# Loading the next batch but one in two parts, head pairs 0 to 5 first

## What was changed

Keys and queries of a batch are loaded in two parts, pairs 0 to 5 (`EARLY = 6`) and pairs 6 to 9, each with semaphores of its own. In step b the first part of batch b + 2 is issued as soon as `score_b` has done pair 5 of batch b: six key DMAs, then, after the wait for the query store, three query DMAs. After the wait for all ten pairs the second part follows in the places of the old DMAs. Phase A takes its products in another order, so that products 0 to 5 use pairs 0 to 5, and waits for the second part at n = 6. The two batches that are loaded ahead of the steps are loaded by twice as many DMAs of the same total size, all in the old places.

```diff
-            def keys(c, k, blk):
+            def keys(c, k, blk, part):
+                pairs = pair_parts[part]
                 for ab in range(2):
                     r = 32 * blk + DH * ab
-                    sp.dma_start(ks[k][r:r + DH, :, ab, :].bitcast(F32),
-                                 k_dram[blk % 2, :, ab, :, c, :].rearrange("p d n -> d p n")).then_inc(ks_in, 16)
+                    sp.dma_start(ks[k][r:r + DH, pairs, ab, :].bitcast(F32),
+                                 k_dram[blk % 2, pairs, ab, :, c, :].rearrange("p d n -> d p n")).then_inc(ks_in[part], 16)
...
-            def queries(c, k):
+            def queries(c, k, part):
                 sp.wait_ge(q_stored, 16 * 2 * (c + 1))
...
                 if exists(b + 2):
+                    sp.wait_ge(b_ready, PAIRS * b + EARLY)
+                    for blk in range(3):
+                        keys(b + 2, k, blk, 0)
+                    queries(b + 2, k, 0)
                     sp.wait_ge(b_ready, PAIRS * (b + 1))
-                    keys(b + 2, k, 0)
-                    keys(b + 2, k, 1)
+                    keys(b + 2, k, 0, 1)
+                    keys(b + 2, k, 1, 1)
                 if exists(b + 1):
                     shifts(b + 1, 1 - k)
                 if exists(b + 2):
-                    queries(b + 2, k)
-                    keys(b + 2, k, 2)
+                    queries(b + 2, k, 1)
+                    keys(b + 2, k, 2, 1)
...
             for blk in range(3):
-                keys(0, 0, blk)
-            queries(0, 0)
+                for part in range(2):
+                    keys(0, 0, blk, part)
+            queries(0, 0, 0)
+            queries(0, 0, 1)
...
             for blk in range(3):
-                keys(1, 1, blk)
+                for part in range(2):
+                    keys(1, 1, blk, part)
...
-            queries(1, 1)
+            queries(1, 1, 0)
+            queries(1, 1, 1)
...
-                if n == 0:
-                    pe.wait_ge(qs_in, 16 * 3 * (c + 1))
-                    pe.wait_ge(ks_in, 16 * 6 * (c + 1))
-                t, g = n // GROUPS, n % GROUPS
+                t, g = n % QT, n // QT
+                if n in (0, EARLY):
+                    pe.wait_ge(qs_in[n // EARLY], 16 * 3 * (c + 1))
+                    pe.wait_ge(ks_in[n // EARLY], 16 * 6 * (c + 1))
```

More of the change, by code:

```diff
@@ L181, in build @@
         con_in, box_in, bias_in = (sem(n) for n in ("con_in", "box_in", "bias_in"))
-        x_in, xres_in, ks_in, vr_first_in, vr_in = (
-            sem(n) for n in ("x_in", "xres_in", "ks_in", "vr_first_in", "vr_in"))
+        x_in, xres_in, vr_first_in, vr_in = (sem(n) for n in ("x_in", "xres_in", "vr_first_in", "vr_in"))
+        ks_in, qs_in = ([sem(f"{n}{part}") for part in range(2)] for n in ("ks_in", "qs_in"))
         high, low = sem("high"), sem("low")
@@ L190, in build @@
         xh_done, xl_done = sem("xh_done"), sem("xl_done")
-        q_ready, qh_done, ql_done, q_stored, qs_in = (
-            sem(n) for n in ("q_ready", "qh_done", "ql_done", "q_stored", "qs_in"))
+        q_ready, qh_done, ql_done, q_stored = (sem(n) for n in ("q_ready", "qh_done", "ql_done", "q_stored"))
         va_ready, va_done, v_done = sem("va_ready"), sem("va_done"), sem("v_done")
@@ L223, in build @@
         wvip_h, wvip_l, wvip_raw = wkip_h, wkip_l, ctx_raw[:, :, 0:DP]
+        EARLY = 6
+        pair_parts = (slice(0, EARLY), slice(EARLY, PAIRS))
         def chunk_heads(c):
@@ L278, in _ @@
             sp.dma_start(ctx_raw[:, :, 0:DP], wv_ip).then_inc(vip_w_in, 16)
-            def keys(c, k, blk):
+            def keys(c, k, blk, part):
+                pairs = pair_parts[part]
                 for ab in range(2):
                     r = 32 * blk + DH * ab
-                    sp.dma_start(ks[k][r:r + DH, :, ab, :].bitcast(F32),
-                                 k_dram[blk % 2, :, ab, :, c, :].rearrange("p d n -> d p n")).then_inc(ks_in, 16)
+                    sp.dma_start(ks[k][r:r + DH, pairs, ab, :].bitcast(F32),
+                                 k_dram[blk % 2, pairs, ab, :, c, :].rearrange("p d n -> d p n")).then_inc(ks_in[part], 16)
             def store_queries(c, k):
-                if not (isinstance(c, int) and c < 2):
-                    sp.wait_ge(qs_in, 16 * 3 * (c - 1))
+                if c >= 2:
+                    for part in range(2):
+                        sp.wait_ge(qs_in[part], 16 * 3 * (c - 1))
                 for part, (done, tile) in enumerate(((qh_done, q_h), (ql_done, q_l))):
@@ L294, in store_queries @@
                                  tile[:].bitcast(F32)).then_inc(q_stored, 16)
-            def queries(c, k):
+            def queries(c, k, part):
                 sp.wait_ge(q_stored, 16 * 2 * (c + 1))
-                for blk, part in enumerate((0, 0, 1)):
-                    sp.dma_start(qs[k][32 * blk:32 * blk + 32, :, :].bitcast(F32),
-                                 q_dram[k, part, 0:PAIRS].rearrange("a r n -> r a n")).then_inc(qs_in, 16)
+                pairs = pair_parts[part]
+                for blk, low_half in enumerate((0, 0, 1)):
+                    sp.dma_start(qs[k][32 * blk:32 * blk + 32, pairs, :].bitcast(F32),
+                                 q_dram[k, low_half, pairs].rearrange("a r n -> r a n")).then_inc(qs_in[part], 16)
             def shifts(c, k):
@@ L359, in _ @@
             for blk in range(3):
-                keys(0, 0, blk)
-            queries(0, 0)
+                for part in range(2):
+                    keys(0, 0, blk, part)
+            queries(0, 0, 0)
+            queries(0, 0, 1)
             store_keys(0, slice(2, B))
             sp.wait_ge(zeroed, 5)
-            sp.wait_ge(ks_in, 16 * 6)
+            for part in range(2):
+                sp.wait_ge(ks_in[part], 16 * 6)
             for blk in range(3):
-                keys(1, 1, blk)
+                for part in range(2):
+                    keys(1, 1, blk, part)
             store_queries(1, 1)
             load_x(2)
-            sp.wait_ge(qs_in, 16 * 3)
+            for part in range(2):
+                sp.wait_ge(qs_in[part], 16 * 3)
             sp.wait_ge(vipn_done, 1)
-            queries(1, 1)
+            queries(1, 1, 0)
+            queries(1, 1, 1)
             sp.dma_start(vip_dram.rearrange("k b n -> (k b) n"), vipn[:]).then_inc(vipn_stored, 16)
```

## What the kernel has to compute

```
q = split_heads(x @ w_q);  k = split_heads(text @ w_k);  v = split_heads(text @ w_v)
out_text = softmax(q k^T / 4) v
out_ip   = softmax(q k_ip^T / 4 + mask_ip) v_ip
out      = (out_text + out_ip) @ w_out + b_out + x
```

## Baseline

| what | value |
|---|---|
| time before, median of 3 runs | 242.59 us (242.35 to 243.57) |
| the profiled execution's own time | 241.66 us |
| its span in the trace | 239.5 us |
| TensorE busy | 192.6 us, 80% |
| VectorE busy | 165.8 us, 69% |
| ScalarE busy | 126.8 us, 53% |
| GpSimd busy | 90.8 us, 38% |
| DMA, all from SP's queue | 37.43 MB, 58.1% of 16 engines |
| mean granted TensorE clock | 0.924 of full |

### Its profile

The page is one execution under the profiler, slowest core; times in us unless marked ns, Lnnn a source line. Parts: engine busy times, 40 slices in busy tenths (PEclk is TensorE's granted clock), DMA queues, the critical chain, the costliest instruction groups (busy, mean ns, idle before and its releaser), DMA issues.

```text
span 239.5 us, 4535 instructions
## 1 busy us (share of the span) xinstructions
PE 192.6 (80%) x1608; PEld 156.2 (65%) x1608; DVE 165.8 (69%) x375; ACT 126.8 (53%) x289; POOL 90.8 (38%) x99
## 2 busy tenths in 40 slices
PE   0799999895998209996989689699979975998962
PEld 0799999795765108776676567666667735675641
DVE  0779894557573157985988697594759784779593
ACT  4654752223691235943955684476347742757750
POOL 6020230004520780737345463742381440645320
PEclk9999999997999956999999999956997996799998
DMA  6989269974876594269629726950684384101211
GB/s 213 393 310 322 93 181 201 326 208 101 273 192 171 167 191 123 70 156 211 187 60 199 224 81 158 210 187 1 142 165 135 97 171 93 55 7 57 55 57 55
DMA packets 34101, 37.71 MB, mean 157 GB/s; under 512 B 10016, under 2 KB 31264, under 8 KB 33952
## 3 DMA queue, kind: packets, MB, share of 16 engines
q1 hardware_dynamic: 34080, 37.43, 58.1%
HBM read 25.63 MB, written 11.47 MB: 155 GB/s over the span
## 4 chain that ended last, share of the span: by engine, by line
PE 45%; DMA 28%; SPq 14%; DVE 6%; issue 4%; ACT 2%; POOL 1%; DVEq 0%; POOLq 0%
PE bank L400 19%; PE bank L469 9%; DMA q_dram<-q_l 8%; DMA ks<-k_dram 8%; PE bank L492 6%; DMA key_w<-k_dram 5%; SPq L284 4%; PE bank L533 4%; SPq L300 4%; PE bank L547 4%; SPq L307 3%; DMA key_w<-q_dram 3%; DMA vip_dram<-vipn 2%; PE bank L505 2%; DVE negmax L983 2%
## 5 line engine op out<-in xcount | busy, mean ns | idle before, releaser
L983 DVE TENSOR_REDUCE negmax<-bank 128x4 f32<-128x448 f32 x80 | 49.7, 621 | 28.8 <-PE bank L469 28.4
L773 ACT ACTIVATE raw<-bank 112x512 f32<-112x512 f32 x80 | 45.9, 600 | 17.4 <-PE bank L492 16.9
L1136 POOL TENSOR_TENSOR x_l<-x_raw,x_h 128x512 fp32r<-128x512 f32 x8 | 11.1, 1388 | 55.6 <-ACT x_h L716 55.6
L469 PE MATMUL bank<-key_w 96*128 96x240 f32 x80 | 20.1, 351 | 10.2 <-DMA key_w<-q_dram 4.4
L469 PE MATMUL bank<-ks,qs 96*128 96x240 f32 x80 | 17.7, 323 | 11.1 <-DMA ks<-k_dram 9.6
L533 PE MATMUL bank<-raw,v 112*32 112x256 f32 x320 | 23.8, 409 | 1.6 <-DVE late L1028 1.0
L469 PEld LDWEIGHTS bank<-key_w 96*128 96x128 f32 x80 | 14.5, 232 | 16.2 <-issue 7.9
L400 PE MATMUL bank<-ctx_hl,key_w 128*128 128x448 f32 x72 | 17.3, 406 | 7.2 <-DVE ctx_hl L911 7.2
L469 PEld LDWEIGHTS bank<-ks,qs 96*128 96x128 f32 x80 | 13.3, 214 | 15.2 <-issue 11.8
L547 PE MATMUL bank<-raw,con 112*32 112x256 f32 x320 | 22.9, 394 | 0.0
L1187 POOL TENSOR_TENSOR late<-late 128x256 f32<-128x256 f32 x20 | 14.6, 729 | 19.7 <-DVE late L1028 19.7
(11 more groups left out here) (102 smaller groups left out, 479.7 us busy)
## 6 DMA issues: line engine op xcount, KB each, us to landing
qs<-q_dram SPq DMA_DIRECT2D x12, 320.0 KB, 5.0
key_w<-q_dram SPq DMA_DIRECT2D x12, 320.0 KB, 5.0
x_raw<-xT SPq DMA_DIRECT2D x8, 384.0 KB, 6.4
q_dram<-q_h SPq DMA_DIRECT2D x8, 384.0 KB, 4.2
q_dram<-q_l SPq DMA_DIRECT2D x8, 384.0 KB, 2.8
late<-x SPq DMA_DIRECT2D x8, 320.0 KB, 3.4
out<-late SPq DMA_DIRECT2D x8, 320.0 KB, 5.6
ks<-k_dram SPq DMA_DIRECT2D x24, 75.0 KB, 3.1
```

Source lines behind the costliest of these rows:

```text
L469: mm = pe.matmul(a_bank[n % 2][:, 2 * KEYS * p:2 * KEYS * (p + 1)], qs[k][0:STACK, 2 * g + p, t * P:(t + 1) * P], ks[k][0:STACK, 2 * g + p ...
L773: nc.scalar.activation(probs[:, p, :], b_banks(b)[p % len(b_banks(b))][0:TEXT, :], ACT.Exp, scale=SCALE).then_inc(p_done, 1)
L983: nc.vector.tensor_reduce(negmax[:, t, :, 2 * g:2 * g + 2].rearrange("p a q -> p q a"), s[:, :, 0:TEXT].rearrange("p (q a) n -> p q a n", ...
L1136: sub = lambda o, a, b: nc.gpsimd.tensor_tensor(o, a, b, ALU.subtract)
```

## Measured

Faster: a run takes 3.9% less time than it did.

The changed kernel takes 232.83 us (median of 4 runs, 232.25 to 233.54) against 242.47 us for the kernel before on the same chip (4 runs, 241.63 to 243.57): ratio 0.9612, interval 0.9565 to 0.9659, so it is faster by 9.6 us. The forecast was 232.5 us. The profiled execution of the changed kernel took 232.25 us, with a span of 230.1 us; the span is 9.4 us shorter than that of the earlier trace rows.

What follows compares the result with a forecast made beforehand. TensorE's waits for keys and queries at batch boundaries were taken as the bound. Waits -9.9, clock -4.9 and start +4.7 sum to -10.1 us: 231.6 us profiled, 232.5 us median; own range 230 to 236, over the cases 228.5 to 240.

Steps and rivals of the forecast that it cites:

- Steps: Boundaries of batches 3 to 7: TensorE's waits for keys or queries go, 7.3 us at 3 to 6, 2.6 at 7.
- the forecast's two terms: Batches 3 to 7: 9.9 us from load waits removed and 4.9 us from TensorE's clock no longer dropping.
- The new order of the products and the second wait: Phase A: reordered products change nothing; waits at n = 6 cost nothing while the second part's loads are there.
- Margins: Steps: first part lands at 127 us, needed at 131.4 us, margin 4.4 us; shift assumed to land in 2.6 us.
- a sign that it is wrong: Prediction wrong if a wait of over a microsecond appears at n = 6 or on the shift.
- Clock: TensorE's drops behind batch 5 and 6 waits go: 3.7 plus 1.2, 4.9 us gained, bounds 0 and 4.9.
- The prediction's reason that the length does not decide: Argument for the clock-unchanged rival (237.4 us, chance 0.27): 1.69 us idle did no harm while 1.84 us did.
- Start: Batches 0 and 1: 18 added DMAs on SP make batch 2 begin 4.7 us late, ends -0.4 and 12.3.
- the step on the landings: Start: store of queries 1 lands 1.0 us sooner (0 to 3.2), `vipn` takes 0.7 us less (0 to 1.4).
- X: Lateness of the whole start, carried to step 0's query store landing: 6.4 us, bounds 2.4 and 10.1 us.
- the lower end of the start: Batch 2's lateness when all bounds fall on the low side, given as -0.4 us.
- I count nothing for the drop at batch 7: Batch 7: no gain or loss counted for its clock drop, as TensorE still waits some 2 us for VectorE.

Runs made afterwards that it cites:

- Both parts, but late: The changed kernel with both load parts issued only after all ten pairs are done, against the kernel before: 237.48 us, ratio 0.973.

## Looking back

### Why the prediction was right

**Steps.** Forecast: -7.3 us at batches 3 to 6 and -2.6 us at batch 7. Shown: no load wait is left. At batches 3 and 4 the distance of first products fell by 1.69 us (22.44 to 20.75) and by 1.67 us (20.90 to 19.23), at batch 5 by 1.81 us (21.04 to 19.23), against waits of 2.03, 1.69 and 1.84 us. At batch 6, where wait and clock can't be told apart in one distance, 5.30 us (24.54 to 19.24) stand against 1.76 + 3.7 = 5.46 us. From batch 6's first product to the first read of A of batch 7 it was 22.38 us and is 18.85 us: 3.5 us against the 2.6 + 1.2 = 3.8 us of the sum. All five together are 14.0 us, and the forecast's two terms are 14.8. The second profiles of both kernels give 13.15 us for the same way, batch 2's first product to batch 7's first read of A (109.97 us before, 96.82 us changed). The new order of the products and the second wait cost nothing, as forecast: a step without its wait was 20.90 - 1.69 = 19.21 us before, and is 19.23 us. The forecast put the end of the load waits down to the early issue. "Both parts, but late" shows that the cut alone ends them, since the first part then leaves ahead of the shift, and that the early issue keeps the shift from becoming late in their place.

**Margins.** The first part was to land 4.4 us ahead of its need. The last query load leaves at 126.02 us and took 3.3 us to land (median of three, by the DMA issues of 119 to 132 us), so it is there at 129.3 us for a product at 133.69 us: 4.4 us. That the figure is the same is luck, since the parts of it did not hold one by one: the six key loads took 4.21 us to issue instead of 2.7, since one of them took 1.60 us, and the smaller query loads landed sooner than the 4.8 us of the earlier trace rows. The second shift DMA, 2.6 us assumed, took 2.60 us at batch 2. The prediction named a wait of over a microsecond on the shift as a sign that it is wrong; the 8.87 us ahead of batch 2 are such a wait, but its own sum for the start had batch 2 wait for the shift, so the sign was put too widely. At batches 3 to 7 the longest is 0.75 us.

**Clock.** Forecast: 4.9 us back, as the drops follow the waits. The granted clock of 1.00 from 112 to 190 us in two profiles of the changed kernel shows that they are gone, and the filled waits show, in one profile, that they hung on the idle time: with the waits kept and the clock held, the stretch from batch 3's first product to batch 7's first read of A took 84.50 us (114.01 to 198.51) instead of 88.86 us, 4.4 us less. The rest, where the drop at batch 7 was filled too, took 37.19 instead of 38.44 us, and batch 3 had begun 1.81 us later for a reason ahead of the edit: -4.4 - 1.2 + 1.8 = -3.8 us, the difference of the spans (239.5 to 235.7). The forecast took its two drops from one execution; in its second profile the kernel before lost its clock behind other boundaries, with nearly the same time, 242.5 us against 241.66 us. The prediction's reason that the length does not decide, no harm from 1.69 us and harm from 1.84 us, does not show it, as the harmless wait is the shorter; the 2.03 us ahead of batch 3, in the same row, do.

**Start.** This is the term that was mis-sized: 4.7 us late at batch 2, and 2.6 us measured, 3.95 us less the 1.35 us that the two profiles differ by ahead of the change. The issues on SP were right: the store of queries 1 is 8.1 - 1.35 = 6.7 us later, as forecast. What failed is the step on the landings. The store of queries 1 was to land 1.0 us sooner and landed 2.3 us sooner (3.50 instead of 5.84 us), and `vipn`'s 0.7 us were 1.8 us (3.61 instead of 5.38 us). The second profiles agree: 3.50 instead of 6.77 us, and 3.55 instead of 5.44 us. So X came to about 3.9 us instead of 6.4 us: step 0's store landed at 86.53 us against 81.28 us before, 5.25 less 1.35. A reading of it, which no run tests, is that a part of the time that the store had waited behind the loads is now spent while SP still issues them. The 2.6 us hang on one pair of profiles: from the high store of queries 0 to batch 2's first product it is 57.78 and 59.40 us in two of the kernel before, 60.38 and 61.40 us in two of the changed one, so 1.0 to 3.6 us, all of it under the forecast's 4.7. A slip besides: the lower end of the start was given as -0.4 us, but the prediction's own terms, X of 2.4 us less 1.7, make 0.7 us. The Trainium skill, "DMA: Bandwidth & Descriptors", Issuing engines are not separate DMA queues, calls a sequencer's time to issue usually small beside the DMA itself. Here one issue is about 0.5 us and a small load lands in 2.6 us, and 18 more issues in a row did cost, so the measurement doesn't bear that out for this queue of small loads.

**Batch 7.** "I count nothing for the drop at batch 7": the stretch from the first read of A to the end is 39.09 us against 38.44 us, 0.65 us lost. In the second profiles of both kernels it is 41.28 us against 38.66 us, 2.6 us lost, so the changed kernel can lose more at that drop than the one before, and nothing was too little. Why it differs between executions is open. What the drop is worth can be read where it is filled: 4.2 us of 41.09 us.

**Sum.** By the two traces: +3.95 us at batch 2, -14.0 us for the five boundaries, +0.65 us behind, which makes -9.4 us, the difference of the spans (239.5 to 230.1). Forecast: +4.7 - 9.9 - 4.9 = -10.1 us. The steps brought 0.8 us less than the sum and the start cost 2.1 us less; 1.35 us of the execution's own start and 0.65 us at the end went the other way. So the mechanism held, but that the span comes within 0.7 us and the median within 0.4 us of the forecast is partly luck: these four differences of 0.65 to 2.1 us nearly cancel.

Open is why the drop falls behind 1.75 us at one boundary and not behind 2.03 us at another, what the early issue gives in time beside the cut alone, and how the cut at 6 compares with 8.

### What to carry to other kernels

A boundary of under 2 us between steps costs more than its length where TensorE's clock falls behind it: read the granted clock of the stretch behind the wait before you price it, and take a second profile of the same kernel, since the boundary that pays can move. Cutting a load in two, with the first part ahead of what used to stand between, takes such a wait away, and issuing that part as soon as its part of the buffer has been read leaves room for the rest. But look who stands next in the queue (here the shift) and what the added issues do where nothing hides them (here the first two batches, which can stay whole). When added issues delay a store behind loads, part of the delay can come back, since the store then lands sooner (here 2.3 of 6.7 us).

### What the runs showed of the hardware

- The clock's drop did not follow from the wait's length: 1.69, 1.93 and 2.03 us of idle time without a drop, 1.75, 1.76, 1.80, 1.84 and 2.40 us with one. With nine products without use in each of these waits, and 22 in the last, the clock stayed at 1.00 for 115.86 us, and the median was 4.5 us lower.
- SP's issue took about 0.5 us per key load, in parts as in whole: twelve of 30 and 45 KB in 5.86 us, six of 75 KB in 3.15 us. One of the six first-part loads in step 2 took 1.60 us instead.
- A store behind loads that were issued over a longer time landed sooner: 3.50 us in two profiles of the changed kernel, 5.84 and 6.77 us in two of the one before.
- With a broadcast whose source is repeated 8 times, in two DMAs, the 16 DMA engines were at 0.73 of their time while the store behind it landed; repeated 16 times, in one DMA, at 0.90, and the kernel was 5.2 us shorter in the median.
- A shift of 20 KB took 2.60 us from issue to landing at batch 2, as long as the median key load of 75 KB.
